# The first convolution's PSUM layout with the column group innermost, and a new list of steps, in a fused vision tower

**Trace summary.** How to read it: one execution, slowest core, us unless ns; L and a number is a source line. 1 busy time by engine, 2 the same in 40 slices (tenths; PEclk the granted TensorE clock), 3 DMA queues, 4 the chain that set the end, 5 groups by cost and what they waited for, 6 DMA issues and landing times.

```text
span 766.1 us, 16903 instructions
## 1 busy us (share of the span) xinstructions
PE 664.9 (87%) x6201; PEld 470.7 (61%) x6201; DVE 610.6 (80%) x1486; ACT 539.1 (70%) x921; POOL 445.2 (58%) x650
## 2 busy tenths in 40 slices
PE   2868774987499999999999999999999878988887
PEld 0555753675367776767676667667766756564534
DVE  7766857898899898999898989998999878784311
ACT  1122332785488888798979897989798878889852
POOL 0066239827981899188927893689358952723300
PEclk9888767998699999999999999999999999999999
DMA  5251019000500052005200430043000300030123
GB/s 86 67 81 36 3 42 126 1 2 1 79 2 9 16 92 57 9 16 86 63 9 16 72 77 8 16 72 76 2 21 18 78 2 21 18 75 22 44 68 69
DMA packets 60982, 31.68 MB, mean 41 GB/s; under 512 B 42660, under 2 KB 55780, under 8 KB 60900
## 3 DMA queue, kind: packets, MB, share of 16 engines
q1 hardware_dynamic: 59628, 30.59, 21.4%
q10 hardware_dynamic: 1272, 0.01, 0.1%
HBM read 20.09 MB, written 10.50 MB: 40 GB/s over the span
## 4 chain that ended last, share of the span: by engine, by line
PE 35%; DVE 29%; ACT 17%; issue 8%; POOL 8%; DMA 3%; SPq 1%; ACTq 0%; POOLq 0%; DVEq 0%
ACT normed L600 6%; DVE bn L829 4%; PE psum L1052 3%; PE psum L1200 3%; PE psum L1195 3%; DVE ge_lo L944 3%; PE psum L1181 3%; POOL st L494 2%; PE psum L1144 2%; DVE zn L840 2%; PE psum L1094 2%; DMA expert_w<-gelu 2%; DVE y L806 2%; PE psum L1207 2%; DVE z L917 2%
## 5 line engine op out<-in xcount | busy, mean ns | idle before, releaser
L484 POOL TENSOR_TENSOR st<-bn 128x16 f32<-128x16 f32 x48 | 27.0, 564 | 220.3 <-DVE bn L829 219.8
L494 POOL TENSOR_TENSOR st<-st,neg_half 128x16 f32<-128x16 f32 x48 | 141.9, 2957 | 3.8
L613 ACT ACTIVATE gelu<-psum,b_col 128x512 f32<-128x512 f32 x128 | 84.1, 686 | 17.5 <-PE psum L1168 11.4
L600 ACT ACTIVATE normed<-h,st 128x64 f32<-128x64 f32 x256 | 87.0, 431 | 0.0
L944 DVE TENSOR_TENSOR ge_lo<-gelu,ge_hi 128x1024 f16<-128x1024 f32 x64 | 79.0, 1235 | 9.0 <-ACT ge_hi L618 8.4
L829 DVE BATCH_NORM_STATS2 bn<-h 128x6 f32<-128x64 f32 x512 | 70.2, 216 | 3.5 <-ACT h L562 3.2
L618 ACT ACTIVATE ge_hi<-gelu 128x1024 f16<-128x1024 f32 x64 | 67.7, 1058 | 5.9
L1200 PE MATMUL psum<-hid_b,ew 128*128 128x512 f32 x128 | 66.8, 606 | 2.9 <-ACT hid_b L626 2.7
L1195 PE MATMUL psum<-hid_a,ew 128*128 128x512 f32 x128 | 66.5, 602 | 0.4 <-ACT hid_a L622 0.3
L556 ACT ACTIVATE xpatch<-psum 108x512 f32<-108x512 f32 x64 | 36.4, 594 | 43.1 <-PE psum L1060 42.7
L1207 PEld LDWEIGHTS psum<-fo_w,hid_c 128*128 128x128 f32 x512 | 61.8, 192 | 0.8
(11 more groups left out here) (208 smaller groups left out, 1868.1 us busy)
## 6 DMA issues: line engine op xcount, KB each, us to landing
ew<-expert_w SPq DMA_DIRECT2D x64, 129.0 KB, 2.1
out<-h SPq DMA_DIRECT2D x64, 128.0 KB, 2.4
xpad<-in_x SPq DMA_DIRECT2D x8, 288.0 KB, 5.5
xpad<-in_x SPq DMA_DIRECT2D x8, 272.0 KB, 4.4
xpad<-in_x SPq DMA_DIRECT2D x8, 256.0 KB, 6.4
expert_w<-sp SPq DMA_DIRECT2D x2, 1024.0 KB, 11.5
xpad<-in_x SPq DMA_DIRECT2D x8, 240.0 KB, 6.4
z3T<-in_constants SPq DMA_DIRECT2D x1, 134.0 KB
```

What stands on the lines that cost most here:

```text
L494: link(pool.tensor_tensor(s[:, 7, :], s[:, 6, :], neg_half[:, 0:HT], ALU.pow))
L600: ins = act.activation(u[:, t - HT * g, :], v[:, t, :], ACT.Identity, scale=s[:, 7, t:t + 1], bias=s[:, 1, t:t + 1])
L613: act.activation(gelu[:, u % 2, f, :], psum[:, b, :], ACT.Gelu, bias=b1_col[:, f:f + 1]).then_inc(freed[b], 1)
```

**Old kernel.**

| what | value |
|---|---|
| median of 3 runs | 768.32 us (766.06 to 978.88) |
| the profiled execution | 767.93 us, span 766.1 us |
| TensorE matmul busy | 664.9 us, 87% |
| VectorE busy | 610.6 us, 80% |
| ScalarE busy | 539.1 us, 70% |
| GpSimd busy | 445.2 us, 58% |
| `filters` matmuls (L1052), 192 | 31.0 us (128 of 160 columns) + 23.1 us (64 of 192 columns) |
| `conv` matmul passes (L1040), 64 | 38.7 us, mean 691 ns |
| masking of the filters (L823), 64 | 42.3 us, mean 686 ns |

**Reference program.**

```python
def _L0_tok_ref(x, conv1_w, conv1_b, bn_gamma, bn_beta, bn_mean, bn_var, conv2_w, conv2_b):
    ...
    y = jnp.einsum('oc,bchw->bohw', conv1_w, x) + conv1_b[None, :, None, None]
    y = (y - bn_mean[None, :, None, None]) * (bn_gamma[None, :, None, None] * jax.lax.rsqrt(bn_var + BN_EPS)[None, :, None, None]) + bn_beta[None, :, None, None]
    y = jax.nn.relu(y)
    wdyn = jnp.einsum('ok,bkhw->bohw', conv2_w, y) + conv2_b[None, :, None, None]
    patches = _unfold(x)
    out = jnp.einsum('bckhw,bkhw->bchw', patches, wdyn)
    return out.reshape(b, h * w, c)
...
h = _L0_tok_ref(x, ...)
h = h + _L0_attn_ref(_layernorm(h, axis=-1), ...)
h = h + _L0_ffn_ref(_layernorm(h, axis=-1), ...)
```

**Change tried.**

`conv` keeps its operands and writes PSUM in the order (row, column in the group, group), so the group index, 0 to 3, is innermost; y lies in the same order. `filters` reads and writes runs of four groups, three columns apart. The masking reads PSUM in the new order and writes `filt` in the old one. `SLOT_ORDER` is a new list: the same steps in another order, some of them with the stage's sign changed as they cross the slot's edge (`C z3t 1`, `M ft 1`, `M w1 0 1`).

```diff
@@ -121,23 +121,23 @@
 SLOT_ORDER = """
-  C z3t 1, M w1 0 1, A conv 0, M w1 0 2, M ft 1, B+ split2 1, B+ norm2 1, M low 0, A conv 1, M w1 0 3, C z3t 2,
-  A conv 2, M low 1, M w1 1 0, M w1 1 1, C z3t 3, B logits 0, A conv 3, M w2 0 0, M w2 0 1, C z3t 0, M low 2,
-  M w1 1 2, M w1 1 3, M w2 0 2, B zt 1, A regroup 0, M ft 2, C wi 0, A filters 0 0, C wi 1, A filters 1 0,
-  A prepare 0, M ft 3, M w2 0 3, B scale 1, M w1 2 0, A+ norm0 1, B z 0, B logits 1, C e1 0, A filters 0 1,
-  M w2 1 0, A filters 1 1, B zt 2, A filters 0 2, C wi 2, A filters 1 2, B zt 3, M w1 2 1, B z 1, A regroup 1,
-  M w2 1 1, M low 3, M stats3 0, A filters 0 3, A filters 1 3, M low 4, B logits 2, M w2 1 2, M w1 2 2,
-  A regroup 2, M w2 1 3, A regroup 3, B logits 3, A regroup 4, A patches 0, A patches 1, C e2 0, A patches 2,
-  A patches 3, M w1 2 3, A involve 0, M norm3 0, B kmax, A regroup 5, C e1 1, C wi 3, B qmax, A involve 1,
-  B kshift, M w1 3 0, M w1 3 1, A norm0 0, A prepare 1, C e2 1, M w2 2 0, M stats3 1, C e1 2, A stats0 0,
-  A patches 4, B pool, M w2 2 1, M w1 3 2, M w1 3 3, M low 5, C e1 3, A patches 5, C e2 2, A stats0 1, B qsum,
-  B mix, C wi 4, A regroup 6, M low 6, B mixt, A patches 6, C wi 5, M w2 2 2, B norm2 0, B qt 0, M low 7,
-  M apply3 0, B experts, M w2 2 3, B attend 0, B stats2 0, M w2 3 0, M w2 3 1, B attend 1, C e1 4, A prepare 2,
-  C e2 3, B qt 1, B stats2 1, M w2 3 2, M stats3 2, M w2 3 3, M stats3 3, M split3 0, C e2 4, A regroup 7, B fx 0,
-  C e1 5, A load, A involve 2, C wi 6, A stats0 2, C wi 7, B attend 2, C e2 5, C e1 6, A prepare 3, B- scale 0,
-  B stats2 2, B attend 3, C e1 7, B stats2 3, C e2 6, A patches 7, C e2 7, A involve 3, M norm3 1, B apply2 0,
-  C out 0, A stats0 3, B split2 0, M apply3 1, C out 1, C out 2, M- ft 0, M split3 1, C out 3, B apply2 1, B fx 1,
-  B- zt 0, M- w1 0 0
+  A conv 0, A conv 1, M low 0, M w1 0 2, B+ split2 1, M w1 0 3, C z3t 2, C z3t 3, A regroup 0, M w1 1 0,
+  B+ norm2 1, A conv 2, A+ norm0 1, A conv 3, M w1 1 1, M low 1, M low 2, B logits 0, M w2 0 0, C z3t 0, M w2 0 1,
+  M w1 1 2, A filters 0 0, A filters 1 0, B zt 1, B z 0, M w1 1 3, M w2 0 2, M ft 2, B logits 1, B scale 1,
+  A filters 0 1, M w2 0 3, M ft 3, A filters 1 1, C wi 0, C wi 1, B zt 2, A filters 0 2, M w1 2 0, M w2 1 0,
+  B zt 3, A regroup 1, M low 3, A filters 1 2, M w1 2 1, M w2 1 1, A prepare 0, A filters 0 3, M low 4, B logits 2,
+  A regroup 2, C e1 0, A patches 0, A filters 1 3, B logits 3, A patches 1, C e1 1, M w1 2 2, C e2 0, A regroup 3,
+  C wi 2, A patches 2, M stats3 0, A regroup 4, M w2 1 2, M w1 2 3, A regroup 5, A patches 3, B z 1, B kmax,
+  C wi 3, A involve 0, B qmax, B kshift, M w2 1 3, C e1 2, A involve 1, M w1 3 0, M w1 3 1, M w2 2 0, A prepare 1,
+  M w2 2 1, M stats3 1, A stats0 0, M norm3 0, C e2 1, B pool, M low 5, A patches 4, M w1 3 2, A stats0 1,
+  M w1 3 3, B qsum, C e2 2, C e1 3, B mix, M low 6, C wi 4, B mixt, C wi 5, A norm0 0, A patches 5, M w2 2 2,
+  A regroup 6, M low 7, B qt 0, M w2 2 3, M apply3 0, A patches 6, B experts, B attend 0, M w2 3 0, B norm2 0,
+  B fx 0, M w2 3 1, B stats2 0, B attend 1, B stats2 1, A prepare 2, C e2 3, A regroup 7, A involve 2, M stats3 2,
+  C e1 4, M norm3 1, M w2 3 2, C wi 6, A stats0 2, M w2 3 3, M split3 0, M stats3 3, B qt 1, C e2 4, C e1 5,
+  B fx 1, B attend 2, C wi 7, C e2 5, B attend 3, B stats2 2, C e1 6, C e1 7, A load, A patches 7, B stats2 3,
+  C e2 6, B apply2 0, C e2 7, A involve 3, A stats0 3, C out 0, C out 1, B- scale 0, B split2 0, C out 2,
+  M apply3 1, B- zt 0, M- ft 0, M- ft 1, M split3 1, C out 3, M- w1 0 0, B apply2 1, A prepare 3, C- z3t 1,
+  M- w1 0 1
 """
@@ -820,9 +820,10 @@
 
             def filters(im, hh, r):
                 b = bank_a.full(dve, im, "filters", hh, r)
-                dve.tensor_tensor(filt[hh].rearrange("p (g r w) -> p g r w", r=PR, w=W)[:, :, r, :],
-                                  psum[0:PK, b, :].rearrange("p (g w) -> p g w", w=W),
-                                  bandmask[:, :].unsqueeze(1).to_broadcast([PK, RG, W]), ALU.mult).then_inc(freed[b], 1)
+                dve.tensor_tensor(filt[hh].rearrange("p (g r a w) -> p g r a w", r=PR, a=WP, w=PW)[:, :, r, :, :],
+                                  psum[0:PK, b, :].rearrange("p (g w a) -> p g a w", a=WP, w=PW),
+                                  bandmask[:, :].rearrange("p (a w) -> p a w", w=PW).unsqueeze(1)
+                                  .to_broadcast([PK, RG, WP, PW]), ALU.mult).then_inc(freed[b], 1)
 
             def stats(kind, ap, c):
                 for t in range(TPC * c, TPC * c + TPC):
@@ -1037,7 +1038,8 @@
                 b = bank_a.claim(pe, im, "conv", c)
                 pe.matmul(psum[0:Y_HI_ROWS, b, :], bias_rows[:, B_CONV:B_CONV + Y_HI_ROWS], ones3[:, :], start=True,
                           stop=False)
-                pe.matmul(psum[0:Y_HI_ROWS, b, :], conv_w[:, :], xpad[:, 1 + TPC * c:1 + TPC * c + TPC, 1:W + 1],
+                pe.matmul(psum[0:Y_HI_ROWS, b, :].rearrange("p (t w a) -> p t a w", a=WP, w=PW), conv_w[:, :],
+                          xpad[:, 1 + TPC * c:1 + TPC * c + TPC, 1:W + 1].rearrange("p t (a w) -> p t a w", a=WP),
                           start=False, stop=True).then_inc(filled[b], 1)
 
             def filters(im, hh, r):
@@ -1046,11 +1048,11 @@
                     pe.wait_ge(prep_dve, 3)
                 b = bank_a.claim(pe, im, "filters", hh, r,
                                  needs=[("conv", c) for c in range(CHUNKS)] if (hh, r) == (0, 0) else [])
-                y = y16[:, :].rearrange("p (g r a w) -> p g r a w", r=PR, a=WP, w=PW)[:, :, r, :, :]
-                o = psum[0:PK, b, :].rearrange("p (g a w) -> p g a w", a=WP, w=PW)
+                y = y16[:, :].rearrange("p (g r w a) -> p g r w a", r=PR, a=WP, w=PW)[:, :, r, :, :]
+                o = psum[0:PK, b, :].rearrange("p (g w a) -> p g w a", a=WP, w=PW)
                 for k in range(3):
-                    mm = pe.matmul(o[:, :, :, k::3], tap_w[:, hh, r, k, :, :].rearrange("p i j -> p (i j)"),
-                                   y[:, :, :, k::3], start=True, stop=True)
+                    mm = pe.matmul(o[:, :, k::3, :], tap_w[:, hh, r, k, :, :].rearrange("p i j -> p (i j)"),
+                                   y[:, :, k::3, :], start=True, stop=True)
                 mm.then_inc(filled[b], 1)
 
             def patches(im, g):
```

**After the run.** The edit saved 0.87% of the run time.

The changed kernel takes 761.69 us, the median of 10 runs (the kernel before: 768.47 us beside it). The ratio is 0.9913, with a 95% interval of 0.9894 to 0.9932: 0.9% faster. One run of each kernel, of 871.98 and 978.88 us, fell in a slower state and does not count in the ratio. The profiled execution took 762.78 us, with a span of 761.0 us.

What follows compares the result with a forecast made beforehand. The prediction took the steady part to be bound by TensorE. Its sum was 768 - 12 (filters) + 1 (convolution) + 1 (start) = 758 us, with a range of 747 to 771.

Steps and rivals of the forecast that it cites:

- TensorE sets the pace of a steady slot: Steady part, 300 to 385 us: TensorE busy 82.63 of 85 us; a microsecond saved there is worth nearly one microsecond.
- The filters go from half pace to full: Filters matmuls on TensorE: runs of four elements give full pace, saving 14 us, 12 of it after the first image.
- on both sides: Filters matmuls: the step of three elements in both read and write sets 0.85 ns a column against 0.41.
- The convolution's write step would be hidden behind its fp32 pace: First convolution's PSUM write, step of four fp32 elements: slack of its fp32 passes hides most; 1 us allowed.
- the strongest way to slower: First convolution: the PSUM step doubles its passes, 27 us come on TensorE, and the time is about 781 us.
- the 1 us that was allowed: First convolution: allowance of 1 us for what its fp32 slack does not hide of the PSUM write step.
- The masking that reads PSUM with a step keeps its time: Masking on VectorE: reads PSUM with a step, and its 686 ns should stay.
- The new list, 1 us lost at the start and 2 us either way: New step order: changes which waits show; 2 us allowed either way, and 1 us lost at the start.
- the later preparation step that loads the experts' second half: Start: prepare 3 goes behind the first image's involve steps and loads the experts' second half later; 1 us lost.

**Why the prediction was right in the end, and wrong in one term.**

**The main cause.** The new layout lets the fp16 matmuls that make the tap weights read and write in runs of four elements, and it alone makes the kernel 1.3% faster: with the new layout and the old list of steps the kernel took 757.13 us, ratio 0.9869 (0.9838 to 0.9900). The new list gives part of it back: with both, the kernel takes 761.69 us, ratio 0.9913 (0.9894 to 0.9932). The forecast was 758 us in a range of 747 to 771, so the measured time lies inside and on the forecast side; of the 10 us that it promised 6.8 came.

**TensorE sets the pace of a steady slot: right.** The forecast argued that a microsecond off TensorE is worth nearly one there. With the layout changed alone TensorE's busy time in a slot fell from 76.33 to 75.02 us, and the slot from 78.5 to 77.1 us. Under the new list the layout took off 0.9 us of busy time (76.3 to 75.4) and 0.85 us of the slot (77.5 to 76.65). So in both a microsecond of busy time was worth about one of the slot; why the layout takes off less busy time under the new list, no run shows.

**The filters go from half pace to full: right in kind, a little too large.** The forecast took 14 us off, 64 steps from 0.43 to 0.22 us. They went to 0.24 to 0.28 us, so 64 x 0.17 = 11 us. That the whole run with the layout alone is 11 us shorter too is in part luck: in its trace three steady slots give 4.3 us, what lies ahead of them gives 7.4 (there one slot of the kernel before had a clock of 0.98, against 1.00), and the last slots and the drain lose 0.9. Its reading that the step of three elements "on both sides" is what slows them is borne out, with unequal shares. Three matmuls took 0.41 to 0.43 us with both steps, 0.40 us with only the write's step of 12 bytes, 0.33 us with only the read's step of 6 bytes, and 0.24 to 0.28 us in runs of four. The Trainium skill, in "PSUM — Partial Sum Buffer", section "Specifications (TRN2)", gives PSUM lines of 8 bytes and says that "any non-contiguous AP slows matmuls significantly"; for these fp16 matmuls with a step of 12 bytes in PSUM the trace agrees (0.40 us and more, where a contiguous fp16 matmul of 512 columns takes 0.21). The runs of four, 16 bytes each, are not contiguous either and lose little (0.24 to 0.28 us).

**The convolution's write step would be hidden behind its fp32 pace: right.** Its two passes of 512 columns took 0.86 us before, with a contiguous write, and 0.86 us after, with a step of 16 bytes. So the strongest way to slower, passes that take twice as long and 781 us in all, didn't occur, nor did the 1 us that was allowed. By the same sentence of the Trainium skill, in "PSUM — Partial Sum Buffer", section "Specifications (TRN2)", these passes would have slowed too; here the measurement decides, and they didn't.

**The masking that reads PSUM with a step keeps its time: right.** 686 ns before, 681 ns after.

**The new list, 1 us lost at the start and 2 us either way: the step that was mis-sized.** The forecast put the new order of the steps at a loss of 1 us, give or take 2. On the old layout the order moved nothing in the sum (768.67 us, ratio 1.0003), on the new layout it lost 4.6 us (757.13 to 761.69), or 3.4 us by the ratios. It is no small term that stays small, but a sum of large ones: with the new list and the old layout the first image's attention came 3.6 us earlier, a steady slot was 1.0 us shorter, the second slot (from the first image's attention to the second's) was 6.1 us longer, and the last slots and the drain 3.8 us longer. The reason given for the loss at the start, the later preparation step that loads the experts' second half, is not what the traces show: in the changed kernel the transpose `kmax` of the first image comes at 78.1 us instead of 82.1, and VectorE takes up the second half of the experts without waiting for its load, which is issued 3.9 us later than before (at 56.0 instead of 52.1 us).

**The clock, which the forecast left out, takes part in the end of the run.** The transpose `kmax` runs once an image. From its seventh run to its eighth the changed kernel takes 77.7 us and the kernel before 74.7, and TensorE's granted clock is 0.96 there, against 1.00. What that is worth can be read where the kernel before ran with only the filters' read made contiguous: two slots of the same work, at 1.00 and at 0.98, took 78.4 and 79.8 us. By this the lower clock costs about 3 us (an estimate), as much as is lost. With the old layout and the new list the clock is 0.98 in this piece, and 2.2 us are lost. The order of the steps may bring the lower clock about, as it falls in a stretch in which TensorE is busy only 5.59 us of 10, but no run tests it, and the new layout with the old list also had 0.98 there. So a part of what is put down to the list at the end may be the clock's.

**What stands in the second slot.** From the first image's attention to the second's at most three of the four stages run. TensorE waits twice in the changed kernel, 9.2 us until 125.3 us and 4.9 us until 149.6 us, both times for VectorE's scaling of the normalized image, which at the second follows GpSimd's norms. With the old list and the new layout it waits 8.8 us until 128.0 us, for another operation of VectorE (the split of the MLP's input), and only 0.2 us for the second scaling. The slot is 5.5 us longer than with the old list (84.1 against 78.6), and 4.5 us of that is time in which TensorE isn't busy (24.2 against 19.7), about what the second wait adds. Two attempts to get it back failed. With two MLP steps moved ahead of the second wait the kernel took 770.46 us, because one of them waits 5.7 us for an eviction that VectorE runs behind the same scaling. With the first scaling step put back in its old place it took 764.85 us, and the second wait stayed at 4.1 us. So where the list loses time in this slot is shown, and why VectorE's second scaling comes late against TensorE's other work is not.

**What to carry to other kernels.**

Compare the pace of a matmul, columns by start to start, with that of its neighbours in the same type; half the pace at the same column count points at the access patterns, and the cure is to store the data upstream so that runs of a few elements are contiguous, above all where PSUM is written. Put the strided side on the operation with slack, here the fp32 passes. A change of layout and a change of the order of steps should be timed apart: here one was worth 11 us, the other cost 3 to 5 on top of it and nothing without it, and two steps moved in the order cost 9. And read the granted clock of each stretch before a loss is put down to the order: 0.02 less of it in a slot went with 1.4 us here.

**What the runs showed that was not expected.**

- A read step of 6 bytes slows an fp16 matmul with a contiguous write to 0.33 us per 512 columns, against 0.24 to 0.28 us with runs of four elements.
- fp32 passes write PSUM 16 bytes apart at no cost: 0.86 us a pair either way.
- Moving two steps of 167 in the list made the kernel 1.2% slower (761.69 to 770.46 us).
- From the seventh `kmax` to the eighth the kernel before held the full granted clock, while the changed kernel (0.96), the two with the layout or the list alone (0.98) and the two with steps moved in the new list (0.94 and 0.96) did not. The one with the lowest clock took longest there, 79.6 us against 74.7 before.
